# A fused two-layer attention and feed-forward kernel: last value chunk made for two batches at once, smaller buffer rings, and another order in the gating

### What is the reference?

```python
def _L0_xattn_ref(latents, context, Wq, Wk, Wv, Wo):      # H, KV, HD = 16, 4, 96
    hidden = jnp.concatenate([context, latents], axis=1)   # 722 + 100 keys
    q = (latents @ Wq.T).reshape(b, q_len, H, HD)
    k = (hidden @ Wk.T).reshape(b, s_len, KV, HD)
    v = (hidden @ Wv.T).reshape(b, s_len, KV, HD)
    ...
    scores = jnp.einsum('bkgqd,bksd->bkgqs', q, k) * scale
    attn = jax.nn.softmax(scores.astype(jnp.float32), axis=-1).astype(q.dtype)
    out = jnp.einsum('bkgqs,bksd->bkgqd', attn, v)
    ...
    return out @ Wo.T

def _L1_xattn_ref(x, channel_map, conv_w, bn_gamma, bn_beta):
    ...                                                    # mask: the 60 largest of 100 tokens, by context
    crucial_features = crucial_channels * x
    subcrucial_features = subcrucial_channels * x
    ...                                                    # A_S1, A_S2: one number for each feature and batch
    return crucial_features * A_S1 + subcrucial_features * A_S2

def _L1_ffn_ref(x, A, B, Wr, br):
    router_logits = jnp.einsum('bsd,hd->bsh', x, Wr) + br
    scores = H * jax.nn.softmax(router_logits, axis=-1)
    low = jnp.einsum('bsd,hrd->bshr', x, A)
    out = jnp.einsum('bshr,hor,bsh->bso', low, B, scores)
    return SCALING * out
```

### Which lines change?

One product makes the values of the last chunk for an even batch (rows 0 to 53) and for the batch after it (rows 64 to 117); the odd batch skips that unit and its filler is spread anew over the slots. The context ring has four buffers instead of five, the ring of exponentials three instead of four. The normalisation moves from the start of its slot 4 into the middle of the search of slot 3. The gating runs without loops on a ring of four gate buffers in which the features are multiplied in place; of every four lower parts one goes to VectorE; the router products of a block come after its low-rank products instead of between them.

```diff
@@ -57,7 +57,9 @@
 GT = G * NQ
 GUARD = float(np.log(PS)) / SCALE
 SLOTS = KV * SC
-CR, TR = 5, 3
+PAIR_ROW = 64
+NS_PAIR = (SC - 1) * P + PAIR_ROW + S_LAST
+CR, TR = 4, 3
 PAIRS = NB * J // 2
 EDGE = P + TAPS // 2
...
@@ -356,8 +358,12 @@
         def chunk(c):
             return slice(c * P, min((c + 1) * P, NS)), min(P, NS - c * P)
 
-        def units_at(k):
-
+        def units_at(b, k):
+
+            if b % 2:
+                done = [3 * n if n < 16 else K_UNITS + round(32 * (n - 16) / 14) if n <= 30
+                        else 80 + round(16 * (n - 30) / (LAST - 30)) for n in (k, k + 1)]
+                return [u if u < K_UNITS + 3 * J // 2 else u + J // 2 for u in range(*done)]
             if k < SLOTS:
                 return range(UNITS * k, UNITS * (k + 1))
             at = UNITS * SLOTS + TAIL * (k - SLOTS)
@@ -373,6 +379,22 @@
         def out_slot(m, n):
 
             return next(k for k in range(SLOTS) if 3 * m + n in out_units_at(k))
+
+        def chunk_rows(at, c):
+
+            first = PAIR_ROW if c == SC - 1 and at % 2 else 0
+            return slice(first, first + chunk(c)[1])
+
+        def value_chunk(b, n):
+
+            c = V_ORDER[n]
+            if c == SC - 1:
+                return c, slice(c * P, NS_PAIR), NS_PAIR - c * P
+            return (c,) + chunk(c)
+
+        def parts_signalled(b, n):
+
+            return 2 if n == 2 and b % 2 else 1
 
         def slot(at, k):
...
@@ -526,6 +548,11 @@
                 for l in range(2):
                     sp.dma_start(c16[:, l, :, NC:NS], y_dram[l][:, :, bass.ds(b * NQ, NQ)]).then_inc(lat_loaded, 16)
 
+            def pair_latents(b):
+                for l in range(2):
+                    sp.dma_start(c16[:, l, :, NS_PAIR - S_LAST:NS_PAIR],
+                                 y_dram[l][:, :, (b + 2) * NQ - S_LAST:(b + 2) * NQ]).then_inc(lat_paired, 16)
+
             def first_latents(g):
                 js = slice(4 * g, 4 * g + 4)
                 for l in range(2):
...
@@ -718,9 +748,9 @@
 
             def chunk_lo(at, k):
                 s = slot(at, k)
-                w = chunk(k % SC)[1]
+                own = slice(0, chunk_rows(at, k % SC).stop)
                 pool.wait_ge(exp_done, 2 * s + 4)
-                nc.gpsimd.tensor_tensor(p16[0:w, k % 4, 1, :], p32[0:w, k % 2, :], p16[0:w, k % 4, 0, :],
+                nc.gpsimd.tensor_tensor(p16[own, s % 3, 1, :], p32[own, k % 2, :], p16[own, s % 3, 0, :],
                                         ALU.subtract).then_inc(plo_done, 1)
 
             def out_lo(at, kv):
@@ -829,30 +859,24 @@
                     masked_feature(k)
             for k in range(J, 2 * J):
                 masked_feature(k)
-            pool.wait_ge(zeroed, 7)
-            def gate_features(m, par):
+            pool.wait_ge(zeroed, 6)
+            def gate_features(m):
                 pool.wait_ge(sel_ready, m + 1)
-                pool.wait_ge(part_gate, 2 * m - par + 3)
-                if not isinstance(m, int) or m > 1:
-                    pool.wait_ge(x3_ready, m - 1)
-                pool.sem_inc(pool_passed, 1)
-                nc.gpsimd.tensor_tensor(two(xc[:, par, :]), blk_tok(yf, m), two(yt[:, par, :]), ALU.mult).then_inc(gated, 1)
+                pool.wait_ge(part_gate, 2 * m + 2)
+                nc.gpsimd.tensor_tensor(two(gates_g[:, m % 4, :]), blk_tok(yf, m), two(gates_g[:, m % 4, :]), ALU.mult)\
+                    .then_inc(gated, 1)
 
             def gated_low(m):
                 pool.wait_ge(yhi_ready, 3 * J + m + 1)
-                pool.sem_inc(pool_passed, 1)
                 nc.gpsimd.tensor_tensor(part_tok(y_tok, m, 1), two(blk(x, m)), part_tok(y_tok, m, 0),
                                         ALU.subtract).then_inc(ylo_ready, 1)
 
-            for par in range(2):
-                gate_features(par, par)
-            with pool.Fori(1, J // 2) as i:
-                for par in range(2):
-                    gate_features(2 * i + par, par)
-                for par in range(2):
-                    gated_low(2 * i - 2 + par)
-            for par in range(2):
-                gated_low(J - 2 + par)
+            gate_features(0)
+            for m in range(1, J + 1):
+                if m < J:
+                    gate_features(m)
+                if (m - 1) % 4 != 1:
+                    gated_low(m - 1)
 
 
         @block.scalar
@@ -953,13 +977,14 @@
                     .then_inc(acc_hi, 1)
 
             def value_hi(b, n):
+                c, _, w = value_chunk(b, n)
+                if c == SC - 1 and b % 2:
+                    return
                 acc_part(b, KB + n)
-                c = V_ORDER[n]
-                w = chunk(c)[1]
                 if not isinstance(b, int) or b > 0:
                     act.wait_ge(pv_step, slot(b - 1, SLOTS - SC + c) + 5)
                 nc.scalar.activation(v16[0:w, 0, c, :, 0:HD], heads_of(acc[0:w, V_BANK[n], 0:KD]), ACT.Copy,
-                                     scale=1.0 / WS).then_inc(acc_hi, 1)
+                                     scale=1.0 / WS).then_inc(acc_hi, parts_signalled(b, n))
 
             def context_hi(b, j):
                 n = b * J + j
@@ -974,12 +999,12 @@
 
             def chunk_exp(at, k):
                 s = slot(at, k)
-                w = chunk(k % SC)[1]
+                own = chunk_rows(at, k % SC)
                 act.wait_ge(st_done, s + 2)
                 act.wait_ge(plo_done, s + 1)
-                nc.scalar.activation(p32[0:w, k % 2, :], stp[0:w, 0:GT], ACT.Exp, scale=SCALE).then_inc(exp_done, 1)
-                act.wait_ge(pv_step, s + 1)
-                nc.scalar.activation(p16[0:w, k % 4, 0, :], stp[0:w, 0:GT], ACT.Exp, scale=SCALE).then_inc(exp_done, 1)
+                nc.scalar.activation(p32[own, k % 2, :], stp[own, 0:GT], ACT.Exp, scale=SCALE).then_inc(exp_done, 1)
+                act.wait_ge(pv_step, s + 2)
+                nc.scalar.activation(p16[own, s % 3, 0, :], stp[own, 0:GT], ACT.Exp, scale=SCALE).then_inc(exp_done, 1)
 
             def out_keep(at, kv):
                 act.wait_ge(pv_step, slot(at, SC * (kv + 1)) + 4)
...
@@ -1165,31 +1190,24 @@
             nc.scalar.activation(zs[:, 3, :], zs[:, 2, :], ACT.Sqrt).then_inc(bn_std, 1)
             act.wait_ge(bn_relu, 1)
             nc.scalar.activation(zc[:, :, :], z[:, :, :], ACT.Exp, scale=-1.0).then_inc(bn_exp, 1)
-            def gates(m, par):
-
-                act.wait_ge(gated, m + 1)
-                one = slice(m, m + 1) if isinstance(m, int) else bass.ds(m, 1)
+            def gates(m):
+
+                if m > 3:
+                    act.wait_ge(x3_ready, m - 3)
                 for b in range(SHARE):
-                    step, base = (att[:, kind, one, b:b + 1].rearrange("p o b -> p (o b)") for kind in range(2))
-                    ins = nc.scalar.activation(yt[:, par, b * NQ:(b + 1) * NQ], blk(mask, m)[:, b * NQ:(b + 1) * NQ],
-                                               ACT.Identity, scale=step, bias=base)
+                    ins = nc.scalar.activation(gates_g[:, m % 4, b * NQ:(b + 1) * NQ], blk(mask, m)[:, b * NQ:(b + 1) * NQ],
+                                               ACT.Identity, scale=att[:, 0, m, b:b + 1], bias=att[:, 1, m, b:b + 1])
                 ins.then_inc(sel_ready, 1)
 
-            def square_gated(m, par):
+            act.wait_ge(att_ready, 1)
+            gates(0)
+            gates(1)
+            for m in range(J):
+                if m + 2 < J:
+                    gates(m + 2)
                 act.wait_ge(x3_ready, m + 1)
-                square(1, m, par, sq)
+                square(1, m, m % 2, sq)
                 nc.scalar.activation(part_tok(y_tok, m, 0), two(blk(x, m)), ACT.Copy).then_inc(yhi_ready, 1)
-
-            act.wait_ge(att_ready, 1)
-            for par in range(2):
-                gates(par, par)
-            with act.Fori(1, J // 2) as i:
-                for par in range(2):
-                    gates(2 * i + par, par)
-                for par in range(2):
-                    square_gated(2 * i - 2 + par, par)
-            for par in range(2):
-                square_gated(J - 2 + par, par)
             std(3)
             act.wait_ge(route_step, 6)
             nc.scalar.activation(re[0:NQ, :, :], rt[0:NQ, :, :], ACT.Exp).then_inc(route_exp, 1)
...
@@ -1317,15 +1335,17 @@
 
             def value_unit(b, n, j0):
 
+                c, keys, w = value_chunk(b, n)
                 if j0 == 0:
                     pe.wait_ge(acc_evac, ACC2 + b * PER_B + (2, 2, 3, 3, 4)[n])
-                keys, w = chunk(V_ORDER[n])
+                    if c == SC - 1:
+                        pe.wait_ge(lat_paired, 32 * (b // 2) + 32)
                 for j in (j0, j0 + 1):
                     for l, r in HI_LO:
                         mm = nc.tensor.matmul(acc[0:w, V_BANK[n], 0:KD], c16[:, l, j, keys], wkv[:, r, j, KD:2 * KD],
                                               start=(j == 0 and (l, r) == (0, 0)), stop=(j == J - 1 and l == 1))
```

(142 more changed lines are left out.)

13 lines of the change are left out of this document (5 added, 8 removed).

### Where does the old version spend its time?

The page is one execution under the profiler, slowest core; times in us unless marked ns, Lnnn a source line. Parts: engine busy times, 40 slices in busy tenths (PEclk is TensorE's granted clock), DMA queues, the critical chain, the costliest instruction groups (busy, mean ns, idle before and its releaser), DMA issues. The chain is left out here.

```text
span 2211.4 us, 32608 instructions
## 1 busy us (share of the span) xinstructions
PE 2033.6 (92%) x11700; PEld 1165.1 (53%) x11700; DVE 1688.1 (76%) x4501; ACT 729.6 (33%) x1473; POOL 686.4 (31%) x630
## 2 busy tenths in 40 slices
PE   6989999999999999999999999989979999998177
PEld 3555555555555555555555555545545555554023
DVE  7887797887888868978878878769577664566765
ACT  5222203224224223242232242223353332344681
POOL 4200203224224333242242242212243230233591
PEclk8999999999999999999999999999989999999588
DMA  6554435234324323342252232256243333332002
GB/s 270 190 198 158 148 95 152 70 73 135 72 65 132 77 77 117 75 136 84 62 147 61 70 104 77 54 204 207 87 134 113 107 133 138 112 119 91 1 0 119
DMA packets 143417, 246.88 MB, mean 112 GB/s; under 512 B 69602, under 2 KB 94306, under 8 KB 136802
## 3 DMA queue, kind: packets, MB, share of 16 engines
q1 hardware_dynamic: 138660, 236.75, 34.0%
q0 software_dynamic: 4608, 8.20, 1.5%
HBM read 208.60 MB, written 26.21 MB: 106 GB/s over the span
## 5 line engine op out<-in xcount | busy, mean ns | idle before, releaser
L1816 DVE TENSOR_SCALAR_CACHE_REDUCE over<-t,best 128x622 f16<-128x622 f32 x640 | 521.7, 852 | 0.9
L1312 PE MATMUL acc<-c,wkv 128*128 128x411 f16 x2304 | 428.6, 339 | 4.7 <-DMA c<-latent_split 3.7
L723 POOL TENSOR_TENSOR p<-p,p 128x400 f16<-128x400 f32 (+1 forms) x224 | 217.0, 969 | 676.8 <-ACT p L982 676.4
L1325 PE MATMUL acc<-wkv,c 128*128 128x384 f16 (+1 forms) x1920 | 345.4, 333 | 0.0
L980 ACT ACTIVATE p<-stp 128x400 f32<-128x400 f32 (+1 forms) x224 | 112.5, 502 | 651.4 <-PE stp L1386 648.6
L1312 PEld LDWEIGHTS acc<-c,wkv 128*128 128x128 f16 x2304 | 222.8, 98 | 183.2 <-issue 11.9
L1546 PE MATMUL acc<-y_tok,w_c 128*128 128x400 f16 x1536 | 269.2, 335 | 3.9 <-DVE w_c L1753 3.9
L1325 PEld LDWEIGHTS acc<-wkv,c 128*128 128x128 f16 (+1 forms) x1920 | 188.9, 101 | 130.5 <-issue 15.2
L1546 PEld LDWEIGHTS acc<-y_tok,w_c 128*128 128x128 f16 x1536 | 150.2, 98 | 117.2 <-DVE w_c L1753 5.1
L1911 DVE TENSOR_REDUCE head_max<-sco 100x1 f32<-100x822 f32 x128 | 129.3, 1010 | 69.9 <-PE sco L1366 69.4
L1251 PE MATMUL acc<-y,w 128*128 128x400 f16 x960 | 165.7, 336 | 7.6 <-DVE w L1753 6.8
(11 more groups left out here) (277 smaller groups left out, 2899.4 us busy)
## 6 DMA issues: line engine op xcount, KB each, us to landing
t<-ctx SPq DMA_DIRECT2D x64, 722.0 KB, 4.4
c<-ctx SPq DMA_DIRECT2D x128, 361.0 KB, 3.8
w_c<-w SPq DMA_DIRECT2D x32, 1024.0 KB, 4.8
w_a<-wo SPq DMA_DIRECT2D x32, 768.0 KB, 4.5
w<-wq SPq DMA_DIRECT2D x12, 1024.0 KB, 7.5
x<-x SPq DMA_DIRECT2D x4, 1600.0 KB, 11.8
latent_split<-y SPq DMA_DIRECT2D x2, 3200.0 KB, 15.4
out<-x SPq DMA_DIRECT2D x16, 400.0 KB, 2.6
```

Source lines behind the costliest of these rows:

```text
L723: nc.gpsimd.tensor_tensor(p16[0:w, k % 4, 1, :], p32[0:w, k % 2, :], p16[0:w, k % 4, 0, :], ALU.subtract).then_inc(plo_done, 1)
L1312: mm = nc.tensor.matmul(acc[:, K_BANK[m] + h, 0:SH], wkv[:, l, j, m * P:(m + 1) * P], c16[:, r, j, half(h, SH)], start=(j == 0 and l == 0 ...
L1325: mm = nc.tensor.matmul(acc[0:w, V_BANK[n], 0:KD], c16[:, l, j, keys], wkv[:, r, j, KD:2 * KD], start=(j == 0 and (l, r) == (0, 0)), stop= ...
L1816: nc.vector.tensor_scalar(over[:, side, :], t32[:, 2 * (q % TR) + side, NQ:NC], lst[:, side, probe:probe + 1], None, ALU.is_gt, ALU.add, a ...
```

### What were the times without the change?

| | |
|---|---|
| time, median of 3 runs | 2208.57 us (2205.17 to 2209.43) |
| the profiled execution: time, span | 2213.31 us, 2211.4 us |
| TensorE busy | 2033.6 us, 92% of the span |
| VectorE busy | 1688.1 us, 76% |
| ScalarE busy | 729.6 us, 33% |
| GpSimd busy | 686.4 us, 31% |
| mean granted TensorE clock | 0.96 of full speed |

### Did it help?

New time over old: 0.9844, so faster.

| | before | after |
|---|---|---|
| time, median | 2209.0 us (4 runs) | 2176.84 us (4 runs, 2171.34 to 2178.65) |
| ratio | 1 | 0.9844 [0.9829, 0.9859] |
| span of the profiled execution | 2211.4 us | 2176.8 us |
| TensorE busy | 2033.6 us | 1985.4 us |
| VectorE busy | 1688.1 us | 1701.2 us |

The kernel became 32 us faster. The times of the guards (the small product of each head group that hands the maxima to the next group) say where. At the first one the changed kernel is 9.5 us behind, at the last one 30.8 us ahead, so it gains 40.3 us between them. Another 3.3 us come between the last guard and the convolution. Everything from the convolution to the end takes as long as before.

A forecast was written before the change was run, and what follows sets the result against it. The prediction took TensorE to bound the attention stage and GpSimd the gating. From 2208.6 us it took 35 us for the attention and 7 us for the gating, giving 2167 us, range 2146 to 2190.

The forecast's parts named there:

- 35 us from the attention: Attention stage, bound by TensorE: 59 us of TensorE time freed, 24 us taken off for VectorE, about 35 us stay.
- The moved normalisation: Attention, normalisation one slot earlier: half of some 27 us of peak-score waits comes back, 14 us gained.
- the pairing of the last value chunks: Attention: 192 of 384 last-chunk matmuls go at 0.205 us, 39 us; the rest running like full chunks, 6 us more.
- VectorE setting the pace of those slots: Odd batches, slots from 16 on: less filler, same search, so VectorE sets the pace; 24 us taken off.
- at most a few us, and should be hidden: Context ring of four buffers instead of five: costs at most a few us at each start of a batch, hidden.
- four low parts leave GpSimd, so 7 us: Gating, bound by GpSimd: four low parts leave, 8.5 us, counted as 7 us with the grouped router products.
- the ring of three exponential buffers costs nothing: Attention: ScalarE's exponentials find the ring of three free, as TensorE has passed that slot by its own order.
- The strongest way to the other side: VectorE takes all TensorE frees; shorter context ring costs eight batches about 2 us each: 2217 us; chance of slower 0.04.

### Why was the prediction right in its time and wrong in its parts?

The forecast was 2167 us, 42 us less, and the kernel took 2176.84 us, 32 us less. Direction and range held. The forecast had 35 us from the attention, and at its last head group the kernel was 30.8 us ahead; it had 7 us from the gating, and from the convolution ahead of it to the end the kernel took 130.2 us instead of 130.7. That the attention's sum came so near is luck: two errors inside it stood against each other. The moved normalisation was priced at 14 us and gave some 31; the pairing of the last value chunks was priced at 45 us before deductions, and with it, its rings and the new gating the kernel is as fast as with the normalisation moved alone.

The traces say what TensorE did between the first and the last guard, the small product of each head group of the attention that hands its maxima on (us; half clock is 1.2 instead of 2.4 GHz):

| kernel | length | TensorE busy | idle | of the length, at half clock |
|---|---|---|---|---|
| before | 1212.4 | 1173.9 | 38.5 | 30.7 |
| normalisation moved alone | 1177.7 | 1162.8 | 14.9 | 13.7 |
| pairing alone, with its smaller rings | 1195.9 | 1144.7 | 51.2 | 51.2 |
| the whole change | 1172.1 | 1136.6 | 35.5 | 34.1 |
| the change, with three search levels of each odd batch moved | 1161.8 | 1132.4 | 29.4 | 23.9 |

**Main cause: the normalisation's place.** The forecast gave 14 us to moving the normalisation of each head group from behind a search into the middle of the one before it, and expected half of some 27 us of waits back as other waits. With this move alone the kernel took 2178.28 us (ratio 0.9859, interval 0.9833 to 0.9885), the whole change 2176.84 us (0.9844, 0.9829 to 0.9859). TensorE's waits for the normalisation fell from 24.7 to 0.4 us, and only 1.4 us came back as waits for the peaks. What the forecast left out was the clock: of the six waits of over 2 us five were followed by 3.4 or 6.8 us at half clock, 20.5 us together between 420 and 1400 us, and with the normalisation moved alone there was none. Between the guards 23.6 us less idle time and 11.1 us less busy time for the same 6943 matmuls, most of it clock, make the 34.7 us.

**The step that failed: the pairing as the largest term.** The forecast took 45 us from the last chunk's halved work (192 matmuls at 0.205 us, and 6 us from the rest), and of these and the 14 us above it let VectorE take back 24. The price was too high to begin with: a 54-key product seemed dearer than a full chunk's 0.176 us because part of them ran at half clock behind those waits. With the normalisation moved alone they took 0.177 us each, 67.9 us together, so 9 of the 45 us belonged to the normalisation. The pairing then brought the 67.9 us down to 33.5.

Only part of that arrived. The pairing alone gave 2203.62 us (0.9979, 0.9965 to 0.9992), some 5 or 6 us: 9.5 us lost ahead of the first guard, for which see the context ring below, and 16.5 us gained between the guards. In the odd batches TensorE had 8 us less in slots 16 to 26, while VectorE kept its sixteen search levels there, so the waits for VectorE grew: with the pairing alone those for the normalisation rose from 24.7 to 29.8 us and those for the peaks from 4.7 to 10.8 us, and half-clock time between 420 and 1400 us rose from 20.5 to 41.0 us. In the whole change the waits for the normalisation are gone, but longer waits for peaks and guard rows stand in those slots, and half clock behind them: between 420 and 1400 us the changed kernel's trace again has 20.5 us of it. Against the normalisation's move alone it idles 20.6 us more between the guards and spends 20.4 us more at half clock, which costs some 10 us: together most of the 34 us of matmuls that went. So the odd batches' stages took 148.0 to 148.3 us, against 149.0 to 150.3 with the normalisation's move alone: of the 8 us that TensorE had less to do, one or two were used. The mechanism was in the forecast, as VectorE setting the pace of those slots, but at 24 us for both edits together it was mis-sized and set against the wrong term. Moving three of the sixteen search levels to other slots of the odd stages, and nothing else, brought 2167.28 us (0.9800, 0.9784 to 0.9817), some 9.6 us less than the change, and the intervals do not overlap: that much could still be had there. How much of it is clock the traces do not settle, for the clock varies from run to run: the changed kernel with only one load moved at the start of the attention had the same long waits, and its trace too has 23.9 us at half clock between the guards instead of 34.1.

**The step "at most a few us, and should be hidden": the context ring.** The first head group came 9.5 us late. The ring of four buffers in the kernel before (with another gating, which acts much later) made it 7.4 us late. With the pair's latents loaded behind the context instead of ahead of it the changed kernel was 6.0 us late (2175.23 us, which the time does not tell from 2176.84). At that start sixteen context blocks are wanted at once and the ring's turnaround sets their rate: the conversion of the last block began at 271.4 us with five buffers, at 277.7 us with four, and at 279.4 us with the pair's latents in front. VectorE, which makes its share of the low parts in order, then evacuates keys later: TensorE waited 8.7 us for the staged keys instead of 1.0. In the later stages no such delay shows: with the ring of four in the kernel before the guards stayed 7.4 us late up to 766 us and fell back to 3.7 us at the last one, in a trace that had 6.8 us less at half clock.

**The step "four low parts leave GpSimd, so 7 us": the gating.** From its first product to its last low part the gating took 72.9 us instead of 69.5. The new gating alone gave 2207.67 us (0.9990, 0.9977 to 1.0002). The forecast counted GpSimd's busy time, and that fell nearly as forecast, from 34.8 + 29.6 + 3.4 to 36.7 + 23.6 us, by 7.5 us. But the order changed too. Before, GpSimd did two products and then two low parts and never waited for a low part's input. Now it does product and low part in turn, and the low part of a block waits for the chain addition, square, upper part: 13.1 us of idle time. The addition on that chain became slower as well, 2.35 us instead of 1.39 us. It now starts with GpSimd's next operation: started together with a low part of 1.7 us it took 2.5 us, while a low part took 2.5 us beside an operation of VectorE of 0.98 us that had begun just ahead of it. The Trainium skill, "SBUF — State Buffer", section "Who interferes with whom", says that a VectorE instruction with two SBUF inputs contends with a GpSimd instruction that reads SBUF, and calls the port pair that they share an exclusive lock. The durations come near it: 1.7 and 0.98 us one behind the other would make 2.7 us, against 2.5 measured. That this alone holds the gating back was not borne out, however: with VectorE's order turned the addition took 1.74 us and the stretch 78.7 us, with 23.6 us of GpSimd's idle time ahead of the low parts. These rows point to the length of the chain; the old order of two and two was not put back alone. Only the end of the gating gained: from the last low part to the turned logits 6.3 us instead of 11.2, with the router's products grouped. Behind the last low part TensorE had 35 matmuls left at 0.27 us, and then 23 at 0.19 us; the two were not tried apart.

**The rest of the prediction.** That the ring of three exponential buffers costs nothing held: TensorE's waits for the exponentials are 1.3 us in both traces. The strongest way to the other side, VectorE taking all the freed time and the ring costing 2 us in every batch, came half true for the pairing; the ring cost once, at the start.

Set side by side by their times against the kernel before on the same chip: normalisation alone 31.8 us less, pairing alone 6.5 us less, gating alone 2.5 us less (its interval takes in no gain), all three 32.2 us less and not 40.8. The pairing and the moved normalisation both act on the same slots, and once the normalisation no longer waits, the pairing adds 5.6 us between the first and last guard and costs 9.2 us ahead of them.

### What carries over to other kernels?

A short wait of the bounding engine for a small operation of another one can be worth more than the 192 matmuls that a better product saves: look for it in the waits by line, look at the granted clock just behind it, and let the small operation go into the middle of the long work ahead of it rather than behind it. A group's mean duration holds the clock as well: before a product is called dear, look at what clock it ran. Work taken from one engine in a slot-by-slot schedule is only gained where the other engine's share of the same slots is taken down with it. When an operation is moved from the busiest engine, compare the order around it as well: two and two may hide a chain that one and one lays bare.

### What did the runs show of the hardware that was not expected?

- After an idle time of 3.22 us TensorE was granted 0.57 of its clock over the 4 us from 640 us on, though it had been busy 3.75 of the 4 us ahead of it. Waits of 1.0 to 1.5 us in the same trace were not followed by this, nor was one of 2.25 us; in the changed kernel one of 1.21 us, which ended at 564.4 us, was followed by 3.4 us at half clock. With the same six long waits for the normalisation five were followed by half clock in the kernel before, and four in the kernel before with the ring of four and another gating.
- The products of the 54-key chunk took 0.201 us each where some of them ran at half clock, and 0.177 us where none did, as much as a full chunk's.
- Two transfers with runs of 54 latents took the queue 3.59 us to issue, and the store behind them 2.45 us instead of 0.36 us; the context loads stood behind both.
- The 192 router and low-rank matmuls kept TensorE busy 59.7 us where they alternated between 128 and 9 output rows, and 45.9 us where they came six and six, at mean granted clocks of 0.85 and 0.82. At full clock they started 0.27 us apart with alternation; grouped, a run of six began 1.11 us after the one before, 0.19 us a matmul.
